# Loading x in runs of 4 KB, and putting the turned rows back in order with a strided copy, in a two-layer adapter kernel

## The edit

Partition p of the loaded x holds rows 16p to 16p+15 instead of the rows p, 128+p, 256+p, ...; a transfer of two tiles thus reads one run of 4 KB for each partition instead of two of 2 KB. Tile i now has the rows i, 16+i, 32+i, ..., so the copies out of PSUM write its 128 columns into `x_all` with a step of 16 elements.

```diff
         def place_raw(eng, i, c0, n):
             eng.wait_ge(x_turned, i + 1)
             of = turn_bank(i, c0)[:, P * c0:P * c0 + P * n].rearrange("p (c t) -> p c t", c=n)
-            return x_all[:, c0:c0 + n, P * i:P * i + P], of
+            return x_all[:, c0:c0 + n, :].rearrange("p c (q t) -> p c q t", t=TILES)[:, :, :, i], of
...
             for k, (i, n) in enumerate(PIECES):
-                sp.dma_start(x_piece(k), x[P * i:P * i + P * n, :].rearrange("(t p) d -> p t d", p=P)).then_inc(x_in[k], 16)
+                sp.dma_start(x_piece(k), x.rearrange("(p t) d -> p t d", t=TILES)[:, i:i + n, :]).then_inc(x_in[k], 16)
```

## The program it belongs to

```python
def layer0(x, adapter_ids, weight):               # weight: 16 x 512 x 512
    w = weight[adapter_ids]
    return jnp.einsum('bsi,boi->bso', x, w)

def layer1(x, adapter_mapping, W, b, lora_As, lora_Bs):   # 32 slots, R = 16
    base_out = jnp.einsum('bti,oi->bto', x, W) + b
    A, Bm = lora_As[adapter_mapping], lora_Bs[adapter_mapping]
    lora_h = jnp.einsum('bti,bir->btr', x, A)
    return base_out + jnp.einsum('btr,bro->bto', lora_h, Bm) * 2.0

x = x + layer0(x, itok_B_0_15, L0_cond_weight)    # x: 64 x 32 x 512
x = x + layer1(x, itok_B_0_23, L1_cond_W, L1_cond_b, L1_cond_lora_As, L1_cond_lora_Bs)
```

## Where the time went without the edit

| | |
|---|---|
| time, median of 3 | 154.23 us (154.18 to 154.35) |
| profiled execution | 154.19 us, span 152.2 us |
| TensorE matmul busy | 146.1 us (96%) |
| VectorE / ScalarE / GpSimd busy | 77.8 (51%) / 45.5 (30%) / 58.1 us (38%) |
| DMA | 32.20 MB, mean 212 GB/s over the span |
| transfers of x, issue to landing | 6.9 us (two tiles), 9.3 us (one tile), medians |

### Its profile

The page is one execution under the profiler, slowest core; times in us unless marked ns, Lnnn a source line. Parts: engine busy times, 40 slices in busy tenths (PEclk is TensorE's granted clock), DMA queues, the critical chain, the costliest instruction groups (busy, mean ns, idle before and its releaser), DMA issues.

```text
span 152.2 us, 2892 instructions
## 1 busy us (share of the span) xinstructions
PE 146.1 (96%) x948; PEld 132.7 (87%) x948; DVE 77.8 (51%) x175; ACT 45.5 (30%) x108; POOL 58.1 (38%) x100
## 2 busy tenths in 40 slices
PE   6999899999999999999999999999999999999990
PEld 5689789999898999989898999999899989898760
DVE  2653612549277367433751673557255525656831
ACT  3077811732046115130533153013201320314300
POOL 3000004400871394038603891487239025940400
PEclk9999999999999999999999999999999999999997
DMA  4999999959993858183918383848025001400322
GB/s 90 383 393 378 390 399 415 411 193 339 422 413 88 325 166 318 23 318 100 356 53 310 112 352 72 319 130 354 2 99 177 4 34 65 178 1 4 138 69 69
DMA packets 9534, 32.20 MB, mean 212 GB/s; under 512 B 1264, under 2 KB 2608, under 8 KB 7472
## 3 DMA queue, kind: packets, MB, share of 16 engines
q1 hardware_dynamic: 6640, 23.82, 42.5%
q0 software_dynamic: 2400, 7.87, 14.1%
q10 hardware_dynamic: 480, 0.33, 0.7%
HBM read 27.82 MB, written 4.19 MB: 210 GB/s over the span
## 4 chain that ended last, share of the span: by engine, by line
PE 93%; DVE 3%; ACT 1%; issue 1%; ACTq 0%
PE PA L488 45%; PE PB L501 8%; PE PB L502 8%; PE PB L503 8%; PE PB L512 4%; PE PA L428 4%; PE PB L421 4%; PE PB L521 2%; PE PB L520 2%; PE PB L468 1%; DVE o_tok L703 1%; PE PB L428 1%; PE PA L502 1%; PE PA L503 1%; PE PA L501 1%
## 5 line engine op out<-in xcount | busy, mean ns | idle before, releaser
L488 PE MATMUL PA<-xx,w_raw 128*128 x512 | 71.2, 297 | 0.6 <-ACT xx L346 0.6
L488 PEld LDWEIGHTS PA<-xx,w_raw 128*128 128x128 f32 x512 | 69.2, 191 | 2.8 <-issue 1.0
L306 POOL DMA_INDIRECT out<-o_tok,rows x14 | 16.1, 1147 | 47.3 <-DVE o_tok L703 46.9
L663 DVE TENSOR_TENSOR xx<-PA,xx 128x256 f32 (+4 forms) x32 | 15.4, 481 | 29.7 <-PE PA L488 29.5
L301 POOL CAST a_parts<-a_slots 128x128 fp32r x64 | 22.7, 399 | 9.3 <-issue 9.3
L501 PE MATMUL PB<-w_hi,own 128*128 128x512 f32 x56 | 22.0, 393 | 0.0
L502 PE MATMUL PB<-w_lo,own 128*128 128x512 f32 x56 | 21.9, 391 | 0.0
L503 PE MATMUL PB<-w_hi,own 128*128 128x512 f32 x56 | 21.8, 389 | 0.0
L291 POOL DMA_INDIRECT b_raw<-lora_b,lora_rows x16 | 17.0, 1061 | 4.6 <-issue 4.6
L703 DVE TENSOR_TENSOR o_tok<-PB,bias_sb 128x512 f32<-128x512 f32 x14 | 9.6, 686 | 14.8 <-PE PB L521 14.7
L368 ACT ACTIVATE h_low<-PB 64x256 f32<-64x256 f32 x8 | 3.0, 381 | 46.7 <-PE PB L512 46.7
(11 more groups left out here) (97 smaller groups left out, 126.2 us busy)
## 6 DMA issues: line engine op xcount, KB each, us to landing
w_raw<-weights SPq DMA_DIRECT2D x15, 1024.0 KB, 6.3
w_raw<-x SPq DMA_DIRECT2D x7, 512.0 KB, 6.9
w_raw<-weights SPq DMA_DIRECT2D x2, 512.0 KB, 7.4
w_raw<-w SPq DMA_DIRECT2D x1, 1024.0 KB, 11.0
w_raw<-lora_a SPq DMA_DIRECT2D x1, 1024.0 KB, 12.8
w_raw<-x SPq DMA_DIRECT2D x2, 256.0 KB, 9.3
bias_sb<-bias SPq DMA_DIRECT2D x1, 256.0 KB, 13.2
b_raw<-lora_b,lora_rows POOLq DMA_INDIRECT x16, 5.8
```

Of the source, the lines that this page charges most:

```text
L306: pool.indirect_dma_start(out, bass.IndirectOffsetOnAxis(ap=rows[:, t:t + 1], axis=0), o_tok[:, t % NO, :], None).then_inc(o_out[t % NO], 16)
L488: mm = pe.matmul(banks(h)[:, ob % 2, 0:n], w_raw[:, slot, c, P * ob:P * ob + P], xx[:, c, bass.ds(at, n)], start=(c == 0), stop=(c == C - 1))
L663: dve.tensor_tensor(xx[:, obs, bass.ds(to, n)], banks(h)[:, :, 0:n], xx[:, obs, bass.ds(at, n)], ALU.add)\
```

## A guess before measuring

ScalarE's half-rate copies were taken to delay the first matmul window, after which TensorE, busy to the end, sets the time: 154.2 + 4.3 = 158.5 us, with a range of 153.9 to 159.5.

## Measured

Run time went up by 0.74%.

The kernel after takes 155.28 us, against 154.20 us before in the same rounds: 1.0074 of it, 95% interval 1.005 to 1.0098. It is about 1.1 us slower, which is the direction of the forecast and a quarter of its size. Runs in a slower, disturbed state, here one of 158.31 us, are left out of all ratios.

A forecast was written before the change was run, and what follows sets the result against it.

The forecast's parts named there:

- the direction of the forecast: Whole kernel: slower, 158.5 us against 154.2 us; chance of slower by over 0.2% 0.58.
- the load is off the path: Load of x, 7 to 17 us: TensorE turns without a gap (4.90 of 4.90 us), so longer runs shorten nothing.
- The forecast's way to a gain: Free step, first weights land earlier: first window up to 0.5 us sooner, 153.8 us; chance of faster by over 0.2% 0.11.
- the way of the loss: ScalarE's copies end later; regrouping and first window move by the same 4.2 to 4.8 us, TensorE gives nothing back.
- 12.5 x 1.15 = 14.4 us: ScalarE's twelve full copies and one half copy at half rate, from 7.41 us, ending near 21.8 instead of 17.0 us.
- four copies in 2.30 us: Contiguous copies on ScalarE in the kernel before, read as 0.575 us each.
- the half rate: Copies out of PSUM: an estimate that writes with the 64-byte step go at half the rate, giving 158.5 us.
- The forecast's lower end: ScalarE's copies with each copy's fixed part left out of the doubling: they end nearer 21.2 than 21.8 us.

## Looking back

### Why the prediction had the direction right and the size wrong

**The main cause.** The copies out of PSUM that put the turned rows back in order write with a step of 64 bytes, and such a copy takes 1.08 us on ScalarE instead of 0.60 us (1.06 instead of 0.69 us on VectorE). ScalarE, which makes 12 full copies and a half one, then can't follow TensorE's turns any more; its last copy ends at 18.13 instead of 17.01 us, the first window of matmuls starts at 19.29 instead of 18.22 us, and the time rises by 1.08 us, from 154.20 to 155.28 us. With the strided copies put on the old load the kernel took 155.54 us; with the new load and the old copies 153.88 us, which is not told apart from no effect.

**Right: the load is off the path, by a little.** It was said that longer runs bring nothing, since TensorE turned without a gap while x arrived. The load alone measured 0.9985 of the time before, with an interval from 0.9968 to 1.0001, so a gain of up to 0.5 us isn't excluded. The longer runs do arrive faster: transfers of two tiles landed 1.28 us apart in the kernel after and 1.35 us before. In the kernel before, a turn came 0.44 us or more after its transfer had landed; in the execution of the load alone, where the turns began 0.5 us earlier, three of them came 0.04 us after it, so there TensorE went at the pace of the load. The forecast's way to a gain, by which the first weights land earlier, had nothing to shorten: the first window waited for ScalarE's regrouping, before (0.6 us) and after (1.3 us).

**Right: the way of the loss.** It was said that ScalarE's row of copies would become the longer one, that the first window would move with its end, and that TensorE would give nothing back. End of the copies, start of the first window and time moved by 1.12, 1.07 and 1.08 us. With one copy moved from ScalarE to VectorE, at an unchanged price for each copy, the loss fell from 0.74% to 0.32%; the intervals touch at 0.5%, but the trace agrees, with a row of copies shorter by 0.89 us. So the length of ScalarE's row sets the loss, and not the copies' price as such. With two copies moved the kernel gained nothing (155.40 us), because VectorE came too late to the first of them.

**Wrong: the size of ScalarE's row of copies.** The step that failed was the term "12.5 x 1.15 = 14.4 us", for ScalarE's twelve full copies and a half one at half the rate. Measured were 11.23 us, 3.2 us less. The 1.15 us was the double of 0.575 us, and 0.575 us was taken from four copies in 2.30 us. Two things were wrong in it:

- Those four copies were paced by TensorE, not by ScalarE. TensorE needs 0.87 us for two turns and 0.22 us for the tile of ones between them, 0.55 us a tile. What ScalarE can do alone stood in the timeline's first copies of the kernel before, two in 1.09 us: one of 0.60 us and the next 0.49 us behind it, since neighbouring copies overlap. The double of that is 0.98 us.
- Not all of a copy doubles. The step adds 0.48 us to the 0.60 us of a copy, a factor of 1.8, and 0.39 us to the spacing, from 0.49 to 0.88 us. A half copy took 0.38 us before and 0.66 us after, so the part that grows with size went from 0.22 to 0.42 us for half a copy, 1.9 times: for that part the half rate was nearly right. The forecast's lower end, copies that end near 21.2 instead of 21.8 us, left 0.6 / 12.5 = 0.05 us of each copy out of the doubling, for which it gave no row; by the half copies some 0.16 us of 0.60 do not grow with size.

So 12 x 0.88 + 0.66 = 11.2 us is what ScalarE needs, and 11.23 us is what the trace shows. From the old start at 7.41 us the copies would have ended at 18.6 us, near where they ended with the strided copies on the old load (from 7.35 to 18.52 us). They ended at 18.13 because in the profiled execution they began at 6.90 us; the last section shows what moves this start, which is not shown to belong to the change. Most of the price was absorbed. ScalarE's busy time rose by 4.1 us (45.5 to 49.6 us). Before, ScalarE had stood idle for 2.4 us between its first and its last copy (3.71 us busy of 4.90 in the stretch from 10.9 to 15.8 us, and 0.41 us idle or more before five of its copies), and all of that is filled now; the earlier start took another 0.5 us, and 1.1 us were left. With nearly the same start as before, the strided copies on the old load moved the first window by 1.45 us (18.22 to 19.67 us).

**The price itself.** A step of 2 floats cost 0.04 us a copy on ScalarE and nothing on VectorE; with steps of 4 and of 16 floats a copy took 1.13 and 1.08 us on ScalarE, 1.09 and 1.06 us on VectorE. The price thus begins between 8 and 16 bytes and does not grow from there to 64. The Trainium skill (SBUF — State Buffer, Specifications) says that full bandwidth needs at least two hits to a 16-byte line. By that rule a step of 2 floats is free and steps of 4 and 16 pay; the traces agree, with 0.64 against 1.13 and 1.08 us (0.60 us without a step).

### What to carry to other kernels

To price a slower instruction, take the engine's spacing from a place where it runs back to back, not where another engine paces it, and lay the new row of instructions against the other engine's: only what sticks out beyond the idle time is paid. When rows have to be put back in order by a copy, a step of two floats did it here at almost no cost while a step of four or more took 1.5 to 1.9 times as long. An engine can only take over work from the moment at which it is free. VectorE came to its first copy at 12.28 us in one run and at 13.11 us in another: it hurt with a tile whose bank TensorE wanted back at 12.6 us, and helped with one whose bank was wanted at 14.5 us.

### What was not expected of the hardware

The eight transposes of the first two tiles took 1.09 us in five of the eight profiled executions and 1.40 to 1.45 us in the other three. The kernel before, then the kernel after:

```profile
6.36 1.45 PE L428 MATMUL PA<-cst,w_raw 128*128 128x128 f32 x8
```
```profile
6.20 1.09 PE L428 MATMUL PA<-cst,w_raw 128*128 128x128 f32 x8
```

The profile's stretches give a granted clock of 1.00 (2.4 GHz) from the start, but the records of the clock in the traces begin only at 7.14 us in the kernel before and at 5.99 us in the kernel after. In the kernel before, the transposes start 0.21 us or more apart up to there and 0.11 us apart behind it; in the kernel after they start 0.11 us apart from the second one on. So TensorE goes from half its pace, which fits the lower level of 1.2 GHz, to its full one. This moment lay between 4.5 and 7.1 us in the eight executions, although TensorE had the same matmuls with ones behind it in all of them, from 1.17 us on. It came at 7.0 and 7.1 us with the old load, and at 4.5, 4.9, 6.0 and 7.1 us with the new one; two executions with the old load are too few to tie it to the change, and why it moves stays open.

It moves the first copy by up to 0.9 us from one profiled execution to another (6.47 to 7.41 us, leaving out the step of 4 floats, where x landed late). What that is worth depends on the copies. Where they are strided and follow each other without a gap, a start 0.45 us earlier brought the first window 0.38 us forward; where they are contiguous, a start 0.8 us earlier brought 0.2 us.
